# Expert preparation spread over nine steps, h kept whole, and the routing weights applied in the combination

## The chip, the cores and the metric

The kernel runs on one core of a Trainium2 chip. The metric is the device time of one execution in microseconds, as the median of several runs. The engines are TensorE (PE), VectorE (DVE), ScalarE (ACT) and GpSimd (POOL), which work in order, each through its own list of instructions, and SyncE (SP), whose list here holds nothing but DMA issues and waits.

## The reference

A conditional layer and then a mixture of experts, added to the input:

```python
w = weights[conditions]                          # (32, 64, 64) of 200 matrices
z = jnp.einsum('bct,bcd->bdt', x, w)             # x: (32, 64, 512)
h = z * rsqrt(mean(z * z, -1) + 1e-6) * rms_weight
ht = h.reshape(-1, 512)                          # 2048 tokens
probs = softmax(ht @ router_w)                   # 8 experts
topv, topi = top_k(probs, 2); topv = topv / topv.sum(-1)
g = einsum('td,edf->tef', ht, w_gate); u = einsum('td,edf->tef', ht, w_up)      # F = 256
moe = einsum('te,ted->td', w_dense, einsum('tef,efd->ted', silu(g) * u, w_down))
sh = silu(ht @ sw_gate) * (ht @ sw_up) @ sw_down
out = x + moe + sh
```

## The kernel before

The 2048 tokens are 16 tiles of 128 rows. Each float32 factor is split into two float16 parts, a high and a low one, and a product is three matmuls (`PARTS`).

**Prologue.** For each tile PE multiplies the block diagonal of two condition matrices with x (`condition`), ACT squares and sums (`square`), POOL makes the factor of the norm (`norm_factors`), ACT writes the high part of h (`normalise`) and DVE the low one (`h_low`). h lies in six slots (`HR = 6`). SP turns each tile by a DMA transpose into hT (`turn_h`) and, after each pair of tiles, stores the two to `h_rows` in HBM (`store_h`); a slot is written again when both have landed. PE computes the logits of tile i three pairs later (`route`).

**Steps.** Then follow N = 55 steps t. Steps 0 to 7 are the shared expert for tiles 0 to 7, steps 8 to 46 (R0 = 8, R1 = 47, NR = 39) are 39 routed steps of 128 gathered rows each, steps 47 to 54 the shared expert for tiles 8 to 15. In step t PE does `gate_up(t)` (12 matmuls of 512 columns), `down(t-2)` (6 matmuls) and `transpose_a(t-1)`; ACT does `silu_gate(t)`, `take_y(t-2)`, `scale_rows(t)`, `a_high(t-1)`; DVE does `gated(t)` and `a_low(t-1)`. The rows of a routed step come by an indirect DMA of POOL from `h_rows` (`gather`, four steps ahead), are transposed by a DMA of SP (`turn_rows`, three steps ahead), and its results are scattered to `y_rows` by POOL (`scatter`). Both kinds of rows lie in rings of four slots. PE reads the expert of a routed step from a table with `step_expert`, in `gate_up` after its waits and once more in `down`.

**Routing.** DVE picks the two experts of each token (`choose`), orders the experts by their load (`order_experts`, SP waits for it to load weights), places each token in a slot (`place_slots`), and marks for each token and slot its step, its row in the step, its number and its two weight parts (`mark_steps`, `mark_tokens`, `mark_weights`: four planes; `mark_rows`). PE inverts this with 32 matmuls (`invert`, in step 6) and DVE makes the tables for gather and scatter from the result (`slot_tables`). The routing weight is part of a routed row's scale, so `y_rows` holds weighted rows.

**Expert weights.** Three slots of `stage` (ST = 3) receive an expert's 1.5 MB in three DMAs (`load_expert`). Its preparation: sums of absolute values on ACT (`weight_sums`), the largest of down on DVE (`down_max`), `fold` on PE and `widest` on DVE, `spread` on PE and `weight_scale` on DVE (some 13 small instructions), high parts on ACT (`gate_up_high` for four chunks, `down_high`) and low parts on DVE (`gate_up_low`, `down_low`). Expert n is first needed in step 8 + 4(n-1), called need(n) here. Before, all is placed around `prep_at(n) = need(n) - 3`: the sums in step need-5, fold, widest, spread and weight_scale all in need-4, the parts in need-3 to need-2, `gate_up_low(n, 3)` in need-1, `down_high` in need, `down_low` in need+1. The load for a freed slot is issued in SP's step need+2 of the expert that was there, ahead of `turn_rows` of that step.

**Tail.** In steps 49 to 54 ACT issues the 16 loads of both expert results of a tile (`load_y`), POOL adds the two (`pair_up`), DVE adds them to the sums of x and the shared expert (`combine`, from step R1+3 on), and SP stores a tile.

Of the kernel before, what the change touches and what calls it, by code (L numbers as in the profile page):

```python
# [6 lines left out]
ALU = mybir.AluOpType  # L7
# [7 lines left out]
P = 128  # L15
# [13 lines left out]
def adaln_moe_kernel(nc, x, cond, cond_w, rms_w, router_w, w_gate, w_up, w_down, s_gate, s_up, s_down, out):  # L29
# [17 lines left out]
    HR = 6  # L47
# [12 lines left out]
    with ExitStack() as ctx:  # L60
# [18 lines left out]
        h = sb("h", [P, HR, 2 * D], F16)  # L79
# [5 lines left out]
        marks = ring[:, :, :, :].rearrange("p l s d -> p (l s d)")[:, 0:NM * 4 * NR].rearrange("p (m w t) -> p m w t", w=4, t=NR)  # L85
# [58 lines left out]
        top = sb("top", [P, TOP, NT])  # L144
        top16 = sb("top16", [P, 2, TOP, NT], F16)
# [28 lines left out]
        late = h[:, 4:HR, :].rearrange("p s d -> p (s d)").bitcast(F32)  # L174
# [5 lines left out]
        slot_w = sb("slot_w", [P, NR])  # L180
# [14 lines left out]
        pMarks = pL[:, 2 * NT * E + E:2 * NT * E + E + 4 * NR]  # L195
# [18 lines left out]
        h_stored = [sem(f"h_stored{s}") for s in range(HR // 2)]  # L214
        h_turned = [sem(f"h_turned{s}") for s in range(HR)]
# [21 lines left out]
        rank_ready = sem("rank_ready")  # L237
        order_ready = sem("order_ready")
# [23 lines left out]
        y_loaded = [sem(f"y_loaded{i}") for i in range(NT)]  # L262
        paired = sem("paired")
# [32 lines left out]

        def h_part(i, l):

            return h[:, i % HR, l * D:(l + 1) * D].rearrange("p (c d) -> p c d", c=DC)

# [21 lines left out]
        def _(sp):  # L322
# [26 lines left out]
            def turn_h(i):  # L349

                sp.wait_ge(h_ready, i + 1)
                sp.dma_start_transpose(hT[:, i], h[:, i % HR, :]).then_inc(h_turned[i % HR], 16)

            def store_h(b):

                sp.dma_start(h_rows[b * 2 * P:(b + 1) * 2 * P, :].rearrange("(i p) t -> p i t", p=P),
                             h[:, 2 * b % HR:2 * b % HR + 2, :]).then_inc(h_stored[b % (HR // 2)], 16)
# [31 lines left out]
            sp.wait_ge(cw_loaded[0], 32)  # L389
            load_x(1, 4, 8)  # L390
            load_shared()
            load_x(2, 8, NT)
            for b in range(NP):
                for i in (2 * b, 2 * b + 1):
                    turn_h(i)
                store_h(b)

            for t in range(N):
                if t == 1:
# [3 lines left out]
                    sp.wait_ge(gu_lo_ready, 1)  # L403
# [797 lines left out]
```

## Time and profile before

| | |
|---|---|
| median of 3 runs | 389.12 us (381.61, 389.12, 389.56) |
| the profiled execution | 383.41 us, its span 381.7 us |
| granted TensorE clock, mean | 0.902 of full |
| PE busy | 290.1 us (76%) |
| DVE busy | 225.3 us (59%) |
| ACT busy | 170.8 us (45%) |
| POOL busy | 141.4 us (37%) |
| DMA, bytes moved | 75.65 MB, mean 198 GB/s |

The span is from the first to the last instruction. Busy shares are means over the stages; matmuls are pipelined and their ends are modelled, so a busy PE isn't PE at its peak.

### The profile page before, as it was taken

The page shows a single profiled execution, that of the slowest core. Times are in us where ns is not written, and L with a number is a line of the kernel's source. Part 1 is how long each engine was busy: PE and PEld are TensorE (multiplying, and loading weights), DVE is VectorE, ACT ScalarE, POOL GpSimd, SP SyncE. Part 2 cuts the span into 40 slices and gives each one's busy share as a digit, 9 for nine tenths or more (in the row PEclk, how much of TensorE's full clock was granted, in tenths as well). Part 3 has the DMA queues.
Part 4 walks back from the last instruction along what each step waited for, and adds up shares of the span by engine and source line. Part 5 has one row for each costly group of instructions (what it writes and reads, how often), then busy time and mean ns, then how long its engine had stood idle before and what let it go on. Part 6 is the DMA issues. An engine that isn't in the chain of part 4 may idle for free.

```text
span 381.7 us, 5662 instructions
## 1 busy us (share of the span) xinstructions
PE 290.1 (76%) x1418; PEld 139.7 (37%) x1418; DVE 225.3 (59%) x655; ACT 170.8 (45%) x346; POOL 141.4 (37%) x152
## 2 busy tenths in 40 slices
PE   0667629677727878969787896878889979999950
PEld 0223324233412434434343342434444434544410
DVE  3246367986671584757576474755735414448866
ACT  1287442453340573756566374564634414433210
POOL 4576200010064353433344242442444422224980
PEclk9899657898985899999999998999999989999965
DMA  3899990850039389694939669364568998439997
GB/s 120 322 327 250 246 280 2 345 204 3 0 88 251 83 237 238 197 228 167 253 104 274 159 194 234 97 151 122 136 157 201 239 252 259 103 65 296 397 374 275
DMA packets 91821, 75.65 MB, mean 198 GB/s; under 512 B 70666, under 2 KB 70666, under 8 KB 91792
## 3 DMA queue, kind: packets, MB, share of 16 engines
q1 hardware_dynamic: 80688, 49.59, 50.0%
q0 software_dynamic: 6752, 17.31, 15.5%
q10 hardware_dynamic: 4352, 8.39, 5.9%
q8 instruction: 14, 0.23, 0.3%
q14 instruction: 15, 0.12, 0.1%
HBM read 41.72 MB, written 20.71 MB: 164 GB/s over the span
## 4 chain that ended last, share of the span: by engine, by line
PE 49%; DMA 16%; DVE 16%; issue 10%; POOL 4%; ACT 2%; SPq 1%; POOLq 0%; DVEq 0%; ACTq 0%
PE pG L1066 32%; PE pY L1095 10%; DMA W<-y_rows 4%; DMA ring<-ring 4%; DMA ring<-h_rows,from_rows 3%; DMA cw<-in_L_cond_weights_dram,cond_idx 3%; PE pT L1078 3%; DMA W<-h 2%; POOL cw L449 2%; DVE stage L830 2%; DVE a L794 2%; DVE amax L797 2%; PE pY L1033 2%; ACT silu L934 1%; DVE h L755 1%
## 5 line engine op out<-in xcount | busy, mean ns | idle before, releaser
L1066 PE MATMUL pG<-W,ring 128*128 (+1 forms) x564 | 140.3, 402 | 28.8 <-issue 26.3
L1095 PE MATMUL pY<-W,aT 128*128 (+1 forms) x330 | 84.4, 394 | 10.5 <-DVE aT L812 7.4
L1066 PEld LDWEIGHTS pG<-W,ring 128*128 128x128 f16 x564 | 57.5, 102 | 94.4 <-issue 45.6
L506 POOL DMA_INDIRECT y_rows<-y,to_rows x39 | 41.8, 1073 | 118.8 <-ACT y L959 118.8
L794 DVE SCALAR_TENSOR_TENSOR a<-pG,h,silu 128x256 f32<-128x256 f32 x39 | 18.9, 484 | 70.2 <-ACT silu L934 70.2
L934 ACT ACTIVATE silu<-pG,h 128x256 f32<-128x256 f32 x39 | 18.5, 473 | 81.2 <-PE pG L1066 75.8
L499 POOL DMA_INDIRECT ring<-h_rows,from_rows x39 | 40.6, 1042 | 37.0 <-DVE from_rows L783 26.2
L1095 PEld LDWEIGHTS pY<-W,aT 128*128 128x128 f16 x330 | 32.6, 100 | 53.4 <-issue 15.3
L959 ACT ACTIVATE y<-pY,y_scale 128x512 f32<-128x512 f32 x47 | 32.2, 686 | 37.3 <-PE pY L1095 35.0
L812 DVE TENSOR_TENSOR aT<-pT,aT 128x256 f16<-128x256 f32 x55 | 23.3, 423 | 34.5 <-ACT aT L948 34.4
L941 ACT ACTIVATE a_scaled<-a,r 128x256 f32<-128x256 f32 x55 | 27.5, 500 | 15.4 <-DVE r L801 15.0
L645 DVE SCALAR_TENSOR_TENSOR W<-stage,row_scl,W 128x512 f16<-128x512 f32 x36 | 27.3, 763 | 0.0
L492 POOL TENSOR_TENSOR y<-y,W 128x512 f32<-128x512 f32 x8 | 11.1, 1388 | 42.1 <-ACT y L959 42.0
L513 POOL TENSOR_TENSOR W<-W 128x512 f32<-128x512 f32 x16 | 21.9, 1371 | 11.1 <-DMA W<-y_rows 10.8
L1066 PE MATMUL pG<-W 128*128 128x512 f16 x96 | 25.9, 427 | 0.0
L918 ACT ACTIVATE W<-stage,row_scl 128x512 f16<-128x512 f32 x36 | 25.5, 715 | 0.0
L948 ACT ACTIVATE aT<-pT 128x256 f16<-128x256 f32 x55 | 20.4, 372 | 9.1 <-PE pT L1078 9.1
L797 DVE TENSOR_REDUCE amax<-a 128x1 f32<-128x256 f32 x55 | 23.1, 420 | 1.9
L1078 PEld LDWEIGHTS pT<-ident,a_scaled 128*128 128x128 f32 x110 | 21.1, 199 | 7.3 <-issue 0.9
L1078 PE MATMUL pT<-ident,a_scaled 128*128 128x128 f32 x110 | 22.9, 290 | 0.0
L934 ACT ACTIVATE silu<-pG,unscale 128x256 f32<-128x256 f32 x16 | 7.6, 473 | 28.6 <-PE pG L1066 28.6
L912 ACT ACTIVATE W<-stage 128x1024 f16<-128x1024 f32 x18 | 18.9, 1052 | 0.0
(170 smaller groups left out, 288.3 us busy)
## 6 DMA issues: line engine op xcount, KB each, us to landing
W<-y_rows ACTq DMA_DIRECT2D x16, 512.0 KB, 7.5
h_rows<-h SPq DMA_DIRECT2D x8, 512.0 KB, 3.8
stage<-in_L_ffn_w_gate_dram SPq DMA_DIRECT2D x8, 512.0 KB, 3.7
stage<-in_L_ffn_w_up_dram SPq DMA_DIRECT2D x8, 512.0 KB, 4.6
stage<-in_L_ffn_w_down_dram SPq DMA_DIRECT2D x8, 512.0 KB, 6.5
out_dram<-stage SPq DMA_DIRECT2D x16, 256.0 KB, 2.6
W<-in_x_dram SPq DMA_DIRECT2D x2, 1024.0 KB, 5.3
W<-in_x_dram SPq DMA_DIRECT2D x1, 2048.0 KB, 13.2
```

Of the source, the lines that this page charges most:

```text
L499: g_.indirect_dma_start(out=rows[:, s, :], out_offset=None, in_=h_rows, in_offset=IndirectOffsetOnAxis(ap=from_rows[:, t - R0:t - R0 + 1], ...
L506: g_.indirect_dma_start(out=y_rows, out_offset=IndirectOffsetOnAxis(ap=to_rows[:, t - R0:t - R0 + 1], axis=0), in_=y[:, t % RING, :], in_o ...
L645: ins = v.scalar_tensor_tensor(gu_chunk(W[:, n, 1, 0:GU], c), gu_chunk(stage[:, n % ST, 0:GU], c), row_scl[:, n % 2, c:c + 1], gu_chunk(W[ ...
L794: v.scalar_tensor_tensor(a[:, k, :], pG[k][:, F:2 * F], gate_scale(t), silu[:, k, :], ALU.mult, ALU.mult).then_inc(a_ready, 1)
L797: v.tensor_reduce(amax[:, k:k + 1], a[:, k, :], AX.X, ALU.max, apply_absolute_value=True).then_inc(row_scales, 1)
L918: sc.activation(gu_chunk(W[:, n, 0, 0:GU], c), gu_chunk(stage[:, n % ST, 0:GU], c), ACT.Copy, scale=row_scl[:, n % 2, c:c + 1]).then_inc(g ...
L934: sc.activation(silu[:, k, :], pG[k][:, 0:F], ACT.Silu, scale=gate_scale(t)).then_inc(silu_ready, 1)
L941: sc.activation(a_scaled[:, t % 2, :], a[:, t % 2, :], ACT.Copy, scale=r[:, t:t + 1]).then_inc(as_ready, 1)
L959: sc.activation(y[:, s, :], pY[t % 2][:, :], ACT.Copy, scale=y_scale[:, t:t + 1]).then_inc(y_ready, 1)
L1066: ins = t_.matmul(pG[t % 2][:, :].rearrange("p (m f) -> p m f", m=2), rows_of(t)[:, u * DC + c, :], gu_chunk(W[:, e, w, 0:GU], c), start=( ...
L1078: ins = t_.transpose(a_bank(t)[:, c * P:(c + 1) * P], chunks[:, c, :], ident[:, :])
L1095: ins = t_.matmul(pY[t % 2][:, :], aT[:, t % 2, u, c * P:(c + 1) * P], W[:, e, w, GU + c * D:GU + (c + 1) * D], start=(c == 0 and m == 0), ...
```

## The change

**h.** Ten tiles of h lie in the space of experts 1 and 2 in W (`h_early`), six in `h`, so no slot is written twice. SP issues all 16 transposes, then the stores of tiles 10 to 15, then those of tiles 0 to 9. ACT's sums of expert 1 and POOL's first gather wait for the early ones, the row marks and step tables for the others.

**Loads of the start.** The second quarter of x no longer waits for the first condition matrices; the shared expert's weights and the rest of x wait for the second pair of them.

**Preparation.** Sums of expert n in need-9 and need-8, fold and widest in need-6, spread and weight_scale in need-5, the high and low parts in need-4 to need-2, down_low in need-1 (experts 1 and 2 have steps of their own). The load for a freed slot comes two steps after down_low, in step need(n-3)+1, behind `turn_rows`. `step_scale` is chosen by the step's own group.

**PE.** The expert of step t+1 is read once, in step t behind `gate_up(t)`, and kept for `down`.

**Routing.** Two mark planes instead of four: the step and the step times the token number (from 1 on, so that 0 means an empty place); the second is made by POOL (`mark_tokens`). `place_slots` and `mark_steps` are in step 0, row marks in 1 and 2, `step_tables` in 3, `invert` and `slot_tables` in 4. `invert` has 39 columns per matmul instead of 156. The exponential (with ScalarE's table) is in step 3 instead of 1.

**Routing weights.** With p2 the exponential of the second logit less the first, ACT scales the second expert's rows by p2 (`scale_second`, from step R1+5 on, two per step and the rest after the loop), POOL adds the first's, and DVE's `combine` (from step R1+6 on) multiplies the sum by 1/(1 + p2) and adds it to `sums`.

```diff
+        h_early = W_all[:, 2 * WE:][:, 0:HE * 2 * D].rearrange("p (s d) -> p s d", d=2 * D)
+        h = sb("h", [P, HL, 2 * D], F16)
-        def prep_at(n):
-            return 5 + LEAST * (n - 1)
+        def need(n):
+            return R0 + LEAST * (n - 1)
+        def sums_at(n, m):
+            return (3, 5)[n - 1] + m * (n - 1) if n < 3 else need(n) - 9 + m
+        def fold_at(n):
+            return (4, 7)[n - 1] if n < 3 else need(n) - 6
+        def high_at(n, c):
+            return (5 if n == 1 else need(n) - 4) + (c + 1) // 2
+        def down_low_at(n):
+            return high_at(n, DC - 1) + 1
         def scales_of(t):
-            return min((t - 5) // LEAST + 1, E)
+            return min((t - R0) // LEAST + 1, E)
...
             load_x(0, 0, 4)
-            sp.wait_ge(cw_loaded[0], 32)
             load_x(1, 4, 8)
+            sp.wait_ge(cw_loaded[1], 32)
             load_shared()
             load_x(2, 8, NT)
-            for b in range(NP):
-                for i in (2 * b, 2 * b + 1):
-                    turn_h(i)
+            for i in range(NT):
+                turn_h(i)
+            for b in range(HE // 2, NP):
+                store_h(b)
+            for b in range(HE // 2):
                 store_h(b)
...
-                for n in range(1, NE - ST):
-                    if t == prep_at(n) + 5:
-                        load_expert(n + ST)
-                for g in range(4):
-                    if t == prep_at(E) + 5 + 2 * g:
-                        load_sums(g)
                 if R0 <= t + 3 < N:
                     turn_rows(t + 3)
+                for n in range(ST + 1, NE):
+                    if t == down_low_at(n - ST) + 2:
+                        load_expert(n)
+                for g in range(4):
+                    if t == down_low_at(E) + 2 + 2 * g:
+                        load_sums(g)
...
+            def mark_tokens():
+                pool.wait_ge(steps_marked, 1)
+                pool.wait_ge(const_ready, 10)
+                g_.tensor_tensor(marks[:, 1], marks[:, 0], along(token[:, :, :].rearrange("p k i -> p (k i)"), NR), ALU.mult
+                                 ).then_inc(marks_ready, 1)
             def pair_up(i):
-                pool.wait_ge(y_loaded[i], 16)
+                pool.wait_ge(second_scaled, i + 1)
...
-                v.tensor_tensor(sums[:, i, :], sums[:, i, :], y_mine[:, i, 0, :], ALU.add).then_inc(summed, 2)
+                v.scalar_tensor_tensor(sums[:, i, :], y_mine[:, i, 0, :], first_share[:, i:i + 1], sums[:, i, :],
+                                       ALU.mult, ALU.add).then_inc(summed, 1)
...
             def normalise(i):
                 b = i // 2
                 act.wait_ge(rstd_ready, b + 1)
-                if i >= HR:
-                    act.wait_ge(h_turned[i % HR], 16 * (i // HR))
-                    act.wait_ge(h_stored[b % (HR // 2)], 16 * (b // (HR // 2)))
...
+            def scale_second(i):
+                act.wait_ge(y_loaded[i], 16)
+                act.wait_ge(p2_ready, 1)
+                sc.activation(y_mine[:, i, 1, :], y_mine[:, i, 1, :], ACT.Copy, scale=p2[:, i:i + 1]).then_inc(second_scaled, 1)
...
+            e = [0] * (N + 1)
             for t in range(N + 2):
                 if t < N:
-                    gate_up(t)
+                    gate_up(t, e[t])
                 if t == 0:
                     ranks()
                 for n in range(1, NE):
-                    if t == prep_at(n) - 1:
+                    if t == fold_at(n):
                         fold(n)
-                if t == 6:
+                    if t == fold_at(n) + 1:
+                        spread(n)
+                if t == 4:
                     invert()
+                if t + 1 < N:
+                    e[t + 1] = step_expert(t + 1)
                 if t >= 2:
-                    down(t - 2)
-                for n in range(1, NE):
-                    if t == prep_at(n) - 1:
-                        spread(n)
+                    down(t - 2, e[t - 2])
```

## Rows read from the trace of the kernel before

**Rows 1.** Stretches: length, busy us of each engine (instructions), clock, DMA share, GB/s.

```profile
0.00:57.00 57.00, 28.91 (x231) 14.12 (x232) 26.59 (x76) 26.98 (x59) 25.98 (x50) 0.83 0.96 257
57.00:116.80 59.80, 40.11 (x219) 19.63 (x215) 44.14 (x125) 22.77 (x44) 11.33 (x10) 0.87 0.33 114
116.80:231.20 114.40, 95.53 (x416) 45.38 (x416) 71.14 (x225) 64.19 (x124) 44.68 (x41) 0.94 0.76 198
...
231.20:277.80 46.60, 38.69 (x166) 18.33 (x166) 28.20 (x90) 24.12 (x48) 16.92 (x17) 0.93 0.57 145
277.80:328.80 51.00, 48.20 (x220) 23.75 (x221) 19.48 (x63) 19.80 (x42) 17.68 (x18) 0.97 0.86 213
328.80:381.70 52.90, 38.64 (x176) 18.47 (x175) 35.73 (x78) 12.90 (x30) 24.81 (x19) 0.84 0.80 263
```

**Rows 2.** Timeline, group of steps 24 to 27, and two shared steps: start, us.

```profile
206.18 0.74 DVE L645 SCALAR_TENSOR_TENSOR W<-stage,row_scl,W 128x512 f16<-128x512 f32 x1
...
207.78 4.45 PE L1066 MATMUL pG<-W,ring 128*128 x12 [1.98 <-issue]
...
214.71 0.38 PE L1144 MATMUL pC<-apart,ones 3*128 3x3 f32 x2 [1.08 <-DVE apart L613]
...
216.02 2.76 PE L1066 MATMUL pG<-W,ring 128*128 x12 [0.50 <-issue]
...
231.20 1.12 PE L1066 MATMUL pG<-W,ring 128*128 x4 [1.99 <-issue]
...
341.18 2.75 PE L1066 MATMUL pG<-W,ring 128*128 128x512 f16 x12
...
345.30 2.75 PE L1066 MATMUL pG<-W,ring 128*128 128x512 f16 x12
```

**Rows 3.** DMA issues with median us to landing: 142.7 to 254.7, then 286 to 309.

```profile
stage<-in_L_ffn_w_down_dram SPq DMA_DIRECT2D x4, 512.0 KB, 6.9
...
ring<-ring SPq DMA_TRANSPOSE x21, 4.9
ring<-h_rows,from_rows POOLq DMA_INDIRECT x20, 4.6
...
ring<-h_rows,from_rows POOLq DMA_INDIRECT x5, 6.7
ring<-ring SPq DMA_TRANSPOSE x4, 9.5
```

**Rows 4.** Timeline of the prologue: SP's queue and PE.

```profile
33.62 0.58 SPq L356 DMA_DIRECT2D h_rows<-h  x1
...
34.25 3.69 SPq L352 DMA_TRANSPOSE W<-h  x2
...
42.17 3.78 PE L1033 MATMUL pY<-W,bd 128*128 128x512 f32 x4
```

**Rows 5.** Timeline of the shared steps: a table load, the gather's table, the first routed step.

```profile
65.95 1.28 ACT L994 ACT_TABLE_LOAD   x1
...
106.43 0.20 DVE L783 TENSOR_TENSOR from_rows<-second,pL 128x39 uint32<-128x39 f32 x1
...
116.77 5.30 PE L1066 MATMUL pG<-W,ring 128*128 x12 [9.10 <-issue]
```

**Rows 6.** The tail's timeline, then groups by line: busy us, mean ns, idle before.

```profile
345.96 1.26 POOL L513 TENSOR_TENSOR W<-W 128x512 f32<-128x512 f32 x1 [6.47 <-DMA W<-y_rows]
...
354.79 1.03 ACTq L987 DMA_DIRECT2D W<-y_rows  x2
...
358.99 4.29 POOL L513 TENSOR_TENSOR W<-W 128x512 f32<-128x512 f32 x3 [0.29 <-DMA W<-y_rows]
...
371.88 6.56 DVE L830 TENSOR_TENSOR stage<-stage,W 128x512 f32<-128x512 f32 x10
...
L830 DVE TENSOR_TENSOR stage<-stage,W 128x512 f32<-128x512 f32 x16 | 14.4, 942 | 0.0
...
L918 ACT ACTIVATE W<-stage,row_scl 128x512 f16<-128x512 f32 x36 | 25.5, 715 | 0.0
```

More of the change, by code:

```diff
@@ L777, in slot_tables @@
                 dve.wait_ge(inverse_ready, 1)
-                part = pMarks.rearrange("p (w t) -> p w t", t=NR)
-                v.tensor_scalar(missing[:, :], part[:, 0, :], float(-NONE), float(NONE), ALU.mult, ALU.add)
-                link(v.tensor_scalar(second[:, :], part[:, 1, :], 0.0, float(NT * P), ALU.is_lt, ALU.mult))
-                v.scalar_tensor_tensor(to_rows[:, :], part[:, 1, :], float(NT * P), missing[:, :], ALU.add, ALU.add)
+                link(v.tensor_copy(slot_mark[:, :], pMarks))
@@ L782, in slot_tables @@
+                v.tensor_scalar(second[:, :], slot_mark[:, :], 0.0, float(NT * P), ALU.is_lt, ALU.mult)
+                v.tensor_scalar(missing[:, :], slot_mark[:, :], 0.0, float(NONE), ALU.is_equal, ALU.mult)
+                link(v.scalar_tensor_tensor(taken_off[:, :], slot_mark[:, :], 0.0, slot_mark[:, :], ALU.is_gt, ALU.subtract))
                 link(v.tensor_tensor(second[:, :], second[:, :], missing[:, :], ALU.add))
-                v.tensor_tensor(from_rows[:, :], second[:, :], part[:, 1, :], ALU.add).then_inc(rows_table, 1)
@@ L784, in slot_tables @@
-                link(v.tensor_copy(slot_w[:, :], part[:, 2, :]))
-                link(v.tensor_tensor(slot_w[:, :], slot_w[:, :], part[:, 3, :], ALU.add))
+                v.tensor_tensor(from_rows[:, :], second[:, :], taken_off[:, :], ALU.subtract).then_inc(rows_table, 1)
+                v.scalar_tensor_tensor(to_rows[:, :], missing[:, :], float(NT * P), taken_off[:, :], ALU.add, ALU.subtract).then_inc(rows_table, 1)
             def gated(t):
@@ L868, in _ @@
-                if t == 3:
-                    mark_rows(1)
-                    weights()
-                    mark_weights(0)
-                if t == 4:
-                    mark_rows(2)
-                if t == 5:
-                    mark_weights(1)
-                    mark_rows(3)
-                if t == 6:
-                    slot_tables()
+                    if t == sums_at(n, 1):
+                        down_max(n)
+                    for c in range(DC):
+                        if t == high_at(n, c):
+                            gate_up_low(n, c)
@@ L1021, in _ @@
                         load_y(i)
+                if t >= R1 + 5:
+                    for i in (2 * (t - R1 - 5), 2 * (t - R1 - 5) + 1):
+                        scale_second(i)
+            for i in range(2 * (N + 1 - R1 - 5), NT):
+                scale_second(i)
         @block.tensor
@@ L1079, in transpose_a, with down @@
                 ins.then_inc(aT_ready, 1)
-            def down(t):
+            def down(t, e):
                 pe.wait_ge(alo_ready, t + 1)
```

158 lines of the change are left out of this document (72 added, 86 removed).

## The prediction

> **What bounds the kernel now.** I read the stretches first, because this kernel is a sequence of stages with different limits [rows 1]. Until 57.0 us the DMA engines are busy 0.96 of the time; from there to 116.8 us, the eight shared steps, they are nearly idle (0.33) and DVE is busy 44.1 of 59.8 us with the routing tables; in the routed steps 8 to 46 every engine is partly idle; from 328.8 us eight shared steps and the combination follow. PE is the engine that should set the pace of the steps, so the second view is PE in order of time [rows 2]. Where nothing disturbs it a step takes 345.30 - 341.18 = 4.12 us. A group of four routed steps, which is what one expert's preparation is spread over, should then take 16.5 us. It takes 114.4 / 5 = 22.9 us for steps 8 to 27 and 46.6 / 2 = 23.3 us for steps 28 to 35 [rows 1]. The rows show where the rest goes: gate_up(24) starts at 207.78 after 1.98 us that the view calls issue, and just ahead of it DVE ends the last gate_up_low of the expert at 206.9; then the spread of the next expert waits 1.08 us for DVE, the matmuls run 4.45 us for what takes 2.75 at the full clock, and gate_up(25) starts 8.24 us after gate_up(24). The next group starts at 231.20 with the same 1.99 us [rows 2]. So one step in four pays for a wait on weights that were finished one step too late, for a fold and spread inside one step, and for a clock that falls after these gaps.
>
> **The prologue, 0 to 57.0 us.** SP issues two transposes and one store per pair of tiles: 3.69 us for the two transposes and 0.58 us for the store between them [rows 4]. PE, which is in order, starts the last two condition matmuls at 42.17 only after the routes of tiles 6 and 7, which wait for these transposes. The change puts all eight stores (0.58 us each, 4 MB) behind all sixteen transposes and takes away ACT's waits for free h slots. By the time of tiles 6 and 7 three stores less are ahead (1.7 us of SP), and the transposes no longer share a full DMA (share 0.96) with stores. I take 1.7 us plus about the same again for the traffic: **-3.5 us**, bounds -6 (two more such gains) and 0 (the transposes' own issue, 16 x 1.85 = 29.5 us, could be the limit, and it stays). The stores are not free: 4 MB of them now stand between the last transpose and the first expert load. That stretch has an idle DMA (0.33), which is the cover.
>
> **The shared steps 0 to 7, 57.0 to 116.8 us.** Two waits in a row end it: DVE writes from_rows at 106.43, and then gather, transpose and semaphores take until gate_up(8) at 116.77, PE being idle for 9.10 us of that [rows 5]. The change removes from DVE the split routing weights and two mark planes, gives the token plane to GpSimd, and makes the tables in step 4 instead of 6. By counting through the steps, I place from_rows near 90 us on the old clock instead of 106.4, so the gathers are no longer last. But DVE's remaining list up to step 4 is denser than before (ordering, placing and marking all stand in step 0), the exponential's table load of 1.28 us [rows 5], and another to go back, move from step 1, where ACT had slack, to step 3, in front of expert 1's sums, and step 5 carries a scale of the weights, a high part and the sums of expert 2 ahead of a_high. What is late next is gate_up_low(1,3), in step 7, which gate_up(8) waits for. Of the 9.1 us I count 3.5 as gained: **-3.5 us**. Bounds: -12 (the whole gap and three table operations' worth) to +2 (the token product on GpSimd, which no row shows, holds DVE and costs up to one such add, 1.3 us [rows 6], twice).
>
> **Steps 8 to 27, five groups, 114.4 us.** The change takes away three things in each group: the wait for gate_up_low(n,3), now two steps ahead of its use; the wait of spread(n), now a step after fold(n); and one of two expert reads per routed step, the other now standing ahead of down. That would be 22.9 - 16.5 = 6.4 us, all of it. What stands against it: DVE is busy 71.1 / 5 = 14.2 us and ACT 64.2 / 5 = 12.8 us in a group [rows 1], in a group of 16.5 that is 0.86 and 0.78, and both are in-order engines with fixed places between matmuls. And the DMA engines are busy 0.76 x 114.4 / 5 = 17.4 us per group; without an expert load it is 0.57 x 46.6 / 2 = 13.3 us. 17.4 is more than 16.5: the transfers, whose bytes the change leaves alone, become the floor. How steps go with full DMA is seen where the sums are loaded: there a gather takes 6.7 us and a transpose 9.5 us to land, against 4.6 and 4.9 us in the middle [rows 3]. These two, the scatter's and gather's issue (some 2.4 us) have to fit into four steps: 18.6 / 4 = 4.65 us per step under full DMA, 3.0 us at the usual latencies. I take a group as 19 us, near the 18.6: 95 us, **-19 us**. Bounds 17.4 (-27) and 21 (-9).
>
> **Steps 28 to 35, two groups, 46.6 us.** No expert is loaded here. DMA needs 13.3 us per group; DVE's and ACT's places are left as the limit. 18 us per group: **-10.5 us**, bounds 16.5 (-13.5) and 20 (-6.5).
>
> **Steps 36 to 46, 51.0 us.** The preparation is over in both kernels, the four loads of the sums fall into the same steps, one step earlier and behind the transposes. DMA share is 0.86 already. **-1 us**, bounds -4 and +3.
>
> **From gate_up(47) on, 52.9 us.** Here the change adds: sixteen scalings of the second expert's rows on ACT, each of the size of the 128x512 activation, 0.715 us [rows 6], ahead of the sixteen adds on GpSimd. Before, GpSimd starts its first add at 345.96, as soon as the first load has landed. After, the first scaling stands at the end of ACT's step 52, that is behind the loads that end at 355.82, so the first add starts near 357. ACT then gives two per step (4.12 us) until step 55, eight in all; the other eight adds start near 371. GpSimd takes 4.29 us for three adds with one add of DVE among them, so 1.43 each, and DVE's adds take 0.942 us on average, but 0.656 us where ten of them run after GpSimd is done [rows 6]: the two hold each other up. With one combination for each add, the last eight take 8 x 1.7 = 14 us, to 385; four combinations of 0.7 are left. On the old clock the last combination ends near 388, where it was 378.4. Against that, DVE's steps 50 to 54 lose their combinations and no longer wait for GpSimd, which I count as 1.5 us. **+8 us**, bounds +1 (GpSimd catches up with the loads, as it nearly did before) and +12. The Trainium skill ("SBUF — State Buffer", Who interferes with whom) says that a VectorE instruction with two SBUF inputs and a GpSimd instruction that reads SBUF exclude each other for the whole instruction. By that rule the combination stays in conflict although it is another operation now, and each of the last tiles would cost 1.27 + 0.74 = 2.0 us, which is 2.4 us more in all than my sum has; the trace agrees in kind, and with its 1.43 us for an add the conflict is less than the whole.
>
> **The sum.** -3.5 - 3.5 - 19 - 10.5 - 1 + 8 = -29.5 us. The span of 381.7 becomes 352.2; the profiled execution took 383.4, 1.7 more, so 353.9. The runs before lie between 381.6 and 389.6 with the median at 389.1, 5.7 above the profiled one, and I carry less than half of that, since I don't know which of the two values the new kernel falls on: **356 us**.
>
> **Rivals.** (A) the forecast, some 347 to 366 us, chance 0.53. (B) The DMA becomes the bound in full: the bytes are the same, the ring has four slots, and each transpose stands behind 1.5 MB of weights on SP's queue. For it: 17.4 us of 16.5; against it: nearly a quarter of DMA time is free now. A group stays at 21 us, (21 - 19) x 5 + 4 = 14 us more: 370 us, chance 0.2. (C) The engines fit: groups at 17.4 and 16.5 us and a tail at +2: 356 - 8 - 3 - 6 = 339 us. For it: steps 50 to 54 run at 4.12 us with ACT, DVE and DMA all in use. Chance 0.17. (D) The change doesn't do what it says in its first part: the sums of expert 1 wait for the early stores and for a load that stands behind all of them, so step 3 to 5 slip by the 4 MB. The share of 0.33 speaks against it. Some 8 us more, 364 us, chance 0.05. (E) Slower than before, by one mechanism: an expert's load is now issued at step need-11 and its sums stand at need-9, ahead of ACT's own work for the step, where the load had five steps before. The slack is two steps and a gate_up, 2 x 4.12 + 2.75 = 11.0 us, against 6.9 us for the last third of the load to land [rows 3], 9.5 if it fares as the transposes beside the sums do. Every us beyond 11 is paid by ACT, and by silu, the rows' scaling and the take of y behind it, five times (experts 4 to 8). From a landing of 11 + (389.1 - 356) / 5 = 17.6 us on nothing is gained, and from 11 + (397 - 356) / 5 = 19.2 us the kernel is over 2% slower, 397 us and more. Chance 0.03; the remaining 0.02 is small losses everywhere, near 384.
>
> **How the numbers follow.** The predicted time is that of (A). 340 to 373 us takes in (A), (B), (D) and the upper half of (C). A measurement of this kernel tells about 2% from no change, 7.8 us, so faster means below 381.3: (A) to (D), less a little for their tails, 0.93; the same 0.04; slower 0.03.
>
> **What would show it.** Prologue: the last transpose issued with no store ahead of it, and gate_up(0) near 53.5. Shared steps: from_rows near 87, gate_up(8) near 110, and the idle time ahead of it on gate_up_low, not on a gather. Routed steps: no 1.98 us ahead of each fourth gate_up, a clock at 1.0, groups of 19 and 18 us, DMA share about 0.92 in steps 8 to 27. If the groups are 17, my DMA term was wrong; if they are 21 with landings of 8 us and more, (B). Tail: first add of GpSimd some 28 us after gate_up(47), and the end some 61 us after it, with adds and combinations alternating. If the sums wait for loads on ACT, (E). What would make the prediction wrong most easily is the size of the DMA floor and of the tail.

## The result

| | median | runs | profiled execution |
|---|---|---|---|
| before | 385.37 us | 381.37 to 389.56 (4) | 383.41, span 381.7 |
| changed | 363.0 us | 357.44 to 366.28 (4) | 366.28, span 364.5 |

The ratio is 0.939, with a 95% interval of 0.924 to 0.953. Executions of one kernel fall into a fast and a slow state; the ratios are those of the fast ones, and the profile below is of the slowest of the four executions, a slow one (span 364.5 us at a mean clock of 0.894; the two fast ones 355.6 and 359.1 us at 0.911 and 0.906), so it is 5 to 9 us longer than those.

The stretches of the changed kernel, cut at the same steps as [rows 1] (gate_up of steps 0, 8, 28, 36 and 47); the columns are the same:

```profile
0.00:53.80 53.80, 27.45 (x231) 13.83 (x232) 26.68 (x76) 26.92 (x59) 25.94 (x50) 0.82 0.83 203
53.80:109.60 55.80, 39.88 (x220) 18.83 (x216) 38.22 (x119) 24.40 (x47) 15.38 (x12) 0.86 0.64 216
109.60:210.60 101.00, 90.86 (x418) 44.34 (x419) 69.29 (x224) 61.83 (x121) 41.37 (x39) 0.95 0.84 201
...
210.60:251.50 40.90, 36.05 (x165) 17.54 (x163) 26.13 (x86) 23.45 (x46) 16.79 (x16) 0.92 0.86 172
251.50:301.70 50.20, 45.83 (x223) 23.10 (x223) 20.08 (x68) 20.28 (x45) 18.41 (x18) 1.00 1.00 228
301.70:364.50 62.80, 37.80 (x176) 18.23 (x173) 40.54 (x78) 22.64 (x46) 26.76 (x19) 0.80 0.68 222
```

| stretch | before | changed | difference | forecast |
|---|---|---|---|---|
| prologue | 57.0 | 53.8 | -3.2 | -3.5 |
| steps 0 to 7 | 59.8 | 55.8 | -4.0 | -3.5 |
| steps 8 to 27 | 114.4 | 101.0 | -13.4 | -19 |
| steps 28 to 35 | 46.6 | 40.9 | -5.7 | -10.5 |
| steps 36 to 46 | 51.0 | 50.2 | -0.8 | -1 |
| from step 47 on | 52.9 | 62.8 | +9.9 | +8 |
| span | 381.7 | 364.5 | -17.2 | -29.5 |

Four of the six terms came out within 2 us. The two that missed are the routed steps with preparation in them, and they missed by 10.4 us together. The next views show why, and how the tail went. The first is the chain that the prediction called rival (E): an expert's load on SP's queue and its sums on ACT. Waits of the changed kernel, total us, times, longest:

```profile
ACT W L920 <- DMA stage<-in_L_ffn_w_down_dram: 14.8, 4, 5.5
```

The kernel before has no such line. The largest of the four is expert 8's, in order of time (its load belongs to SP's step 25, its sums to ACT's step 27; the first line is turn_rows(28)):

```profile
202.90 1.23 SPq L397 DMA_TRANSPOSE ring<-ring  x1
...
205.38 0.35 SPq L371 DMA_DIRECT2D stage<-in_L_ffn_w_gate_dram  x1
...
210.59 2.75 PE L1081 MATMUL pG<-W,ring 128*128 x12
...
214.92 1.06 ACT L920 ACTIVATE W<-stage 128x1024 f16<-128x1024 f32 x1 [5.49 <-DMA stage<-in_L_ffn_w_down_dram]
...
217.91 2.74 PE L1109 MATMUL pY<-W,aT 128*128 x6 [4.57 <-DVE aT L832]
...
220.87 2.37 PE L1081 MATMUL pG<-W,ring 128*128 x6
```

gate_up(25) starts at 197.73 and gate_up(28) at 210.59. SP issues the load 7.65 us after gate_up(25), because turn_rows(28), which now stands ahead of it, waits for its gather until 202.85 and then takes 1.23 us to issue; the last third of the weights lands 9.5 us after the load's first issue; ACT stands 5.49 us in step 27 with take_y and the scaling of the rows behind the sums; a_low is late by as much, down(26) waits 4.57 us, its matmuls run at the lower clock (2.74 us instead of 1.46), and gate_up(29) starts 10.28 us after gate_up(28) instead of 4.12.

Not all of the miss is this. The first group, steps 8 to 11, took 22.4 us where 19 was forecast, and it takes 22.4 us in load_early (below) too, where hardly anything waits for a load. Its lines in the changed kernel:

```profile
108.68 0.75 DVE L680 SCALAR_TENSOR_TENSOR W<-stage,row_scl,W 128x512 f16<-128x512 f32 x1 [0.25 <-ACT W L926]
...
109.63 4.45 PE L1081 MATMUL pG<-W,ring 128*128 x12 [2.83 <-issue]
...
120.28 1.47 PE L1109 MATMUL pY<-W,aT 128*128 128x512 f16 x6 [1.67 <-DVE aT L832]
...
125.96 1.47 PE L1109 MATMUL pY<-W,aT 128*128 x6 [1.29 <-DVE aT L832]
```

gate_up(8) starts 0.2 us behind DVE's gate_up_low(1,3) and, after 2.83 us of idle time, runs 4.45 us instead of 2.75; the next two downs wait 1.67 and 1.29 us for a_low.

The last is the tail. Three lines answer to [rows 6]: GpSimd's first two adds, which wait for the first scalings, its last twelve, and DVE's combinations:

```profile
329.29 2.50 POOL L548 TENSOR_TENSOR W<-W 128x512 f32<-128x512 f32 x2 [16.99 <-ACT W L1001]
...
337.72 18.82 POOL L548 TENSOR_TENSOR W<-W 128x512 f32<-128x512 f32 x12 [1.25 <-ACT W L1001]
...
343.96 16.44 DVE L850 SCALAR_TENSOR_TENSOR stage<-W,first_share,stage 128x512 f32<-128x512 f32 x13
```

GpSimd starts 27.6 us after gate_up(47) (forecast 28), having waited 16.99 us for ACT, and then needs 1.57 us for an add in the mean of twelve, and DVE 1.26 us for a combination in the mean of thirteen. Where the two engines alternate, adds of 1.71 us beside combinations of 1.75 us, a pair takes 1.67 us; alone an add takes 1.27 us and a combination 0.74.

### The profile page after: what moved, and what is told of

It reads as the page before. It is cut to its first block, busy times and chain, and to the rows that moved or that the text cites. A ratio compares the mean times of both kernels' runs of the same rounds, so it can differ in the third digit from the quotient of the medians.

```text
span 364.5 us, 5559 instructions
## 1 busy us (share of the span) xinstructions
PE 277.9 (76%) x1418; PEld 135.9 (37%) x1418; DVE 220.9 (61%) x649; ACT 179.5 (49%) x362; POOL 144.6 (40%) x153
## 4 chain that ended last, share of the span: by engine, by line
PE 35%; DMA 23%; issue 13%; DVE 11%; POOL 6%; ACT 5%; SPq 4%; ACTq 1%; DVEq 0%; POOLq 0%
PE pG L1081 19%; PE pY L1109 11%; DMA stage<-in_L_ffn_w_down_dram 8%; DMA ring<-ring 6%; DMA ring<-h_rows,from_rows 4%; DMA cw<-in_L_cond_weights_dram,cond_idx 4%; DVE stage L850 4%; PE pC L1049 2%; POOL y L520 2%; POOL ring L527 2%; PE pT L1093 2%; SPq L397 1%; POOL cw L477 1%; SPq L367 1%; ACT y L967 1%
## 5 line engine op out<-in xcount | busy, mean ns | idle before, releaser
L1081 PE MATMUL pG<-W,ring 128*128 (+1 forms) x564 | 133.4, 388 | 7.2 <-DMA ring<-ring 4.4
L1109 PE MATMUL pY<-W,aT 128*128 (+1 forms) x330 | 87.6, 405 | 26.4 <-DVE aT L832 25.6
L1081 PEld LDWEIGHTS pG<-W,ring 128*128 128x128 f16 x564 | 56.7, 101 | 66.7 <-issue 13.2
L534 POOL DMA_INDIRECT y_rows<-y,to_rows x39 | 39.5, 1013 | 104.1 <-ACT y L967 104.1
L1109 PEld LDWEIGHTS pY<-W,aT 128*128 128x128 f16 x330 | 32.4, 102 | 68.6 <-issue 23.9
L832 DVE TENSOR_TENSOR aT<-pT,aT 128x256 f16<-128x256 f32 x55 | 23.4, 425 | 55.3 <-ACT aT L956 55.0
L527 POOL DMA_INDIRECT ring<-h_rows,from_rows x39 | 43.0, 1103 | 17.1 <-issue 10.4
L815 DVE SCALAR_TENSOR_TENSOR a<-pG,h,silu 128x256 f32<-128x256 f32 x39 | 18.8, 482 | 32.5 <-ACT silu L942 32.5
L942 ACT ACTIVATE silu<-pG,h 128x256 f32<-128x256 f32 x39 | 18.4, 471 | 37.4 <-PE pG L1081 37.4
L949 ACT ACTIVATE a_scaled<-a,r 128x256 f32<-128x256 f32 x55 | 27.6, 501 | 18.6 <-DVE r L822 18.1
L548 POOL TENSOR_TENSOR W<-W 128x512 f32<-128x512 f32 x16 | 23.8, 1517 | 20.4 <-ACT W L1001 20.4
L680 DVE SCALAR_TENSOR_TENSOR W<-stage,row_scl,W 128x512 f16<-128x512 f32 x36 | 26.2, 752 | 2.0 <-ACT W L926 2.0
L920 ACT ACTIVATE W<-stage 128x1024 f16<-128x1024 f32 x18 | 18.9, 1053 | 14.8 <-DMA stage<-in_L_ffn_w_down_dram 14.8
L1093 PEld LDWEIGHTS pT<-ident,a_scaled 128*128 128x128 f32 x110 | 21.9, 199 | 9.0 <-issue 1.9
L1081 PE MATMUL pG<-W 128*128 128x512 f16 x96 | 24.5, 410 | 0.0
L520 POOL TENSOR_TENSOR y<-y,W 128x512 f32<-128x512 f32 x8 | 10.1, 1263 | 29.3 <-ACT y L967 29.2
L956 ACT ACTIVATE aT<-pT 128x256 f16<-128x256 f32 x55 | 20.3, 368 | 1.4 <-PE pT L1093 1.4
L850 DVE SCALAR_TENSOR_TENSOR stage<-W,first_share,stage 128x512 f32<-128x512 f32 x16 | 20.1, 1316 | 0.0
## 6 DMA issues: line engine op xcount, KB each, us to landing
W<-in_x_dram SPq DMA_DIRECT2D x1, 2048.0 KB, 12.3
```

Source lines behind the costliest of these rows:

```text
L527: g_.indirect_dma_start(out=rows[:, s, :], out_offset=None, in_=h_rows, in_offset=IndirectOffsetOnAxis(ap=from_rows[:, t - R0:t - R0 + 1], ...
L534: g_.indirect_dma_start(out=y_rows, out_offset=IndirectOffsetOnAxis(ap=to_rows[:, t - R0:t - R0 + 1], axis=0), in_=y[:, t % RING, :], in_o ...
L548: g_.tensor_tensor(y_mine[:, i, 0, :], y_mine[:, i, 0, :], y_mine[:, i, 1, :], ALU.add).then_inc(paired, 1)
L680: ins = v.scalar_tensor_tensor(gu_chunk(W[:, n, 1, 0:GU], c), gu_chunk(stage[:, n % ST, 0:GU], c), row_scl[:, n % 2, c:c + 1], gu_chunk(W[ ...
L832: v.tensor_tensor(aT[:, t % 2, 1, :], a_bank(t), aT[:, t % 2, 0, :], ALU.subtract).then_inc(alo_ready, 1)
L850: v.scalar_tensor_tensor(sums[:, i, :], y_mine[:, i, 0, :], first_share[:, i:i + 1], sums[:, i, :], ALU.mult, ALU.add).then_inc(summed, 1)
```

## The experiments

Stages in us of every kernel's profiled execution, and the four-step groups from step 8 on. Between kernels that are alike there, steps 36 to 46 take 46.1 to 52.1 us, steps 0 to 7 53.9 to 57.5 and the prologue 53.4 to 55.7; steps 8 to 35 take 126.8 to 131.2 us in those with early loads, and 132.2 to 141.9 in the changed kernel, old_tail and no_scale. No difference inside that is read. Each kernel was timed beside the kernel before, whose median was then 383.6 us (load_early, load_late, old_tail, no_scale), 382.8 (read_twice, spread_same_step, stores_between, best) or 387.1 (the other three), so medians of different groups compare to about 4 us only.

| kernel | median (runs) | span | prologue | 0-7 | 8-27 | 28-35 | 36-46 | tail | groups from steps 8, 12, 16, 20, 24, 28 |
|---|---|---|---|---|---|---|---|---|---|
| before | 385.4 | 381.7 | 57.0 | 59.8 | 114.4 | 46.6 | 51.0 | 52.9 | 26.0 21.7 21.7 21.7 23.4 23.5 |
| changed | 363.0 | 364.5 | 53.8 | 55.8 | 101.0 | 40.9 | 50.1 | 62.8 | 22.4 23.6 17.4 18.6 19.0 24.0 |
| load_early | 353.2 (348.3 to 353.8) | 351.9 | 53.8 | 55.8 | 92.5 | 34.3 | 52.1 | 63.4 | 22.4 17.8 17.7 17.5 17.1 17.4 |
| load_late | 385.2 (380.7 to 390.0) | 379.0 | 53.5 | 56.5 | 116.7 | 43.0 | 46.1 | 63.3 | 20.7 24.4 26.2 21.6 23.8 26.1 |
| old_tail | 350.4 (344.3 to 353.7) | 342.5 | 55.1 | 56.5 | 96.0 | 36.2 | 46.6 | 52.1 | 20.7 20.2 18.8 17.4 18.9 19.3 |
| no_scale | 350.6 (347.8 to 357.0) | 347.8 | 54.3 | 57.5 | 99.6 | 34.3 | 49.1 | 53.0 | 20.7 20.3 18.8 18.7 21.1 17.4 |
| read_twice | 362.9 (362.0 to 367.4) | 360.5 | 55.5 | 53.9 | 101.4 | 38.1 | 48.4 | 63.3 | 24.7 19.3 18.4 20.5 18.4 19.0 |
| spread_same_step | 362.4 (357.8 to 367.4) | 360.2 | 55.7 | 54.2 | 100.3 | 36.3 | 49.2 | 64.5 | 23.9 19.1 19.1 19.1 19.1 19.1 |
| stores_between | 356.6 (353.8 to 359.5) | 352.0 | 57.9 | 56.3 | 94.2 | 34.3 | 46.4 | 62.8 | 22.4 17.8 17.4 19.6 17.0 17.4 |
| exp_in_step1 | 352.2 (349.0 to 355.6) | 349.2 | 55.1 | 53.5 | 93.6 | 34.3 | 48.2 | 64.5 | 22.4 17.8 18.9 17.0 17.5 17.4 |
| tokens_on_dve | 354.9 (353.1 to 355.5) | 353.6 | 53.7 | 56.6 | 97.3 | 33.9 | 48.9 | 63.2 | 20.7 17.8 21.9 18.7 18.2 17.0 |
| best | 345.7 (344.2 to 347.9) | 346.1 | 54.1 | 56.4 | 94.2 | 34.3 | 50.4 | 56.8 | 22.4 18.2 18.4 18.2 17.0 17.4 |
| best_late_combine | 346.7 (344.7 to 352.5) | 342.9 | 53.4 | 55.5 | 93.7 | 34.3 | 48.9 | 57.1 | 22.4 17.8 18.1 18.4 17.0 17.4 |

**load_early** and **load_late**: the expert loads one step earlier or later.

```diff
-                    if t == down_low_at(n - ST) + 2:
+                    if t == down_low_at(n - ST) + 1:     # load_late: + 3
```

> The changed kernel with the loads of experts 4 to 8 issued one step earlier on SP's queue (step down_low+1 instead of down_low+2), nothing else. In the changed kernel's profile (span 364.5) ACT stood 14.8 us in front of the sums of four experts. Theory 1, the load is issued too late for its sums (rival E of the prediction, in part): one step is 4.2 us, waits of 4.2, 2.4, 2.7 and 5.5 us shrink to 0, 0, 0 and 1.3, span 351 us (349 to 354). Theory 2, the DMA engines are the floor and the waits only show where their lack is felt: the waits move to transposes and gathers, span 360 to 365.

> The changed kernel with the same five loads one step later (down_low+3). Theory 1: every one of the five waits grows by a step of 4.2 us, also that of expert 5, which had none but little slack: some 20 us more, span 384 (380 to 389). Theory 2, full DMA is the bound: the same bytes in the same time, span within 5 us of 364.5.

The wait line of load_early and of load_late:

```profile
ACT W L920 <- DMA stage<-in_L_ffn_w_down_dram: 0.7, 1, 0.7
```

```profile
ACT W L920 <- DMA stage<-in_L_ffn_w_down_dram: 31.2, 5, 7.4
```

One line of the source moves the waits from 14.8 to 0.7 and to 31.2 us, and the span from 364.5 to 351.9 (expected 351) and to 379.0 (expected 384). In the runs load_early takes 0.914 (0.900 to 0.929) of the kernel before, and each of its four runs is below each of the changed kernel's; load_late has given back the whole gain: 1.006 (1.001 to 1.010). The rival, full DMA as the bound, falls by the same two runs. A stretch of equal length of the changed kernel and of load_early (columns as above):

```profile
132.00:200.00 68.00, 60.84 (x282) 29.70 (x281) 47.62 (x161) 44.08 (x86) 27.71 (x27) 0.95 0.99 227
```

```profile
132.00:200.00 68.00, 66.69 (x323) 33.28 (x321) 54.25 (x179) 50.10 (x99) 32.19 (x31) 1.00 1.06 254
```

In the same 68 us load_early does 323 matmuls instead of 282, moves 254 GB/s instead of 227, and its granted clock is 1.00 instead of 0.95. Its landings in that stretch (median us):

```profile
stage<-in_L_ffn_w_down_dram SPq DMA_DIRECT2D x4, 512.0 KB, 8.0
...
ring<-ring SPq DMA_TRANSPOSE x16, 4.0
ring<-h_rows,from_rows POOLq DMA_INDIRECT x15, 7.7
```

A gather takes 7.7 us, more than in [rows 3], but a transpose only 4.0; the two and 2.4 us of issue are 14.1 us, within a group of 17.5. What a group of 17.5 us is made of is seen in steps 28 to 35 of load_early, where no expert is loaded:

```profile
202.00:236.40 34.40, 33.82 (x166) 16.93 (x166) 26.02 (x87) 22.79 (x45) 16.51 (x16) 1.00 0.80 182
```

PE is busy 33.82 of 34.40 us at a DMA share of 0.80, and the two groups take 17.4 and 16.9 us. With a share of 1.06 PE is as busy, and the groups take 17.1 to 17.8. So the length of a group is PE's own work here (four steps of 4.11 us, the matmuls of fold and spread, and some tenths of waiting for a_low), and not the DMA engines' 17.4 us.

**old_tail** and **no_scale**: the combination as it was (this leaves the routing weights out), and the combination as changed without ACT's scaling (this leaves the second expert's factor out). The edit of the latter; old_tail adds the plain `tensor_tensor` from step R1+3 on:

```diff
-                pool.wait_ge(second_scaled, i + 1)
+                pool.wait_ge(y_loaded[i], 16)
...
-                if t >= R1 + 5:
-                    for i in (2 * (t - R1 - 5), 2 * (t - R1 - 5) + 1):
-                        scale_second(i)
-            for i in range(2 * (N + 1 - R1 - 5), NT):
-                scale_second(i)
```

> The changed kernel with the combination as it was: no scaling on ACT, the add of GpSimd as soon as a pair has landed, the plain add of DVE from step R1+3 on. It leaves the routing weights out. If the weights in the combination cost the tail its 9.9 us (62.8 us from gate_up(47) on, against 52.9 before), the tail is 53 us and the span 354.5 (353 to 357). Rival: the tail is longer because the loads of the results fare worse in the faster kernel: 60 us or more, span 362 to 365.

> The changed kernel with only the scaling on ACT left out, so that GpSimd adds as soon as a pair has landed; DVE's combination stays a multiply-add from step R1+6 on. It leaves out the second expert's factor. Theory 1, the tail waits because GpSimd starts 17 us later and then alternates with DVE: GpSimd is done about when the steps end, twelve combinations of 0.7 us are left, tail 55 us, span 357. Theory 2, the multiply-add itself is the slow part (1.32 us on average in the changed kernel against 0.94 of the add): tail 60 us or more, span over 362.

The tails are 52.1 and 53.0 us. The cost of the weights in the combination, 9.9 us, is thus the scaling on ACT, at its place in ACT's list, and what it does to GpSimd's start (9.8 us, changed kernel against no_scale); the multiply-add in the place of the add costs 0.9 us at most. no_scale, first add of GpSimd and the combinations behind the steps:

```profile
311.62 2.61 POOL L548 TENSOR_TENSOR W<-W 128x512 f32<-128x512 f32 x2 [6.20 <-DMA W<-y_rows]
...
335.00 10.04 DVE L850 SCALAR_TENSOR_TENSOR stage<-W,first_share,stage 128x512 f32<-128x512 f32 x13
```

The same 13 combinations that take 16.44 us beside GpSimd take 10.04 us where GpSimd is nearly done. (The spans of these two kernels fell below what was expected because steps 8 to 35, which are the changed kernel's, took 132.2 and 133.9 us and not 141.9: the waits for expert loads are 13.2 and 12.8 us in five pieces, none over 3.7 us, where the changed kernel has 14.8 in four, one of 5.5 with a lower clock behind it.)

**read_twice** and **spread_same_step**, both with the early loads: PE's expert reads, or the place of spread, as before the change.

```diff
                 if t >= 2:
                     pe.wait_ge(a_ready, t - 1)
+                e = step_expert(t)
...
                     pe.wait_ge(y_ready, t - 1)
+                e = step_expert(t)
...
-                if t + 1 < N:
-                    e[t + 1] = step_expert(t + 1)
```

```diff
-                    if t == fold_at(n) + 1:
-                        spread(n)
...
+                for n in range(1, NE):
+                    if t == fold_at(n):
+                        spread(n)
```

> The kernel with the early loads, with PE reading the expert as before the change: in gate_up behind its waits and again in down. The kernel before lost 1.98 us ahead of each fourth gate_up, of which 0.9 us lay behind DVE's last instruction. If the reads cost what I put down to them, a routed step of this kernel gets 0.2 to 0.4 us longer: groups of 17.5 us become 18.3 to 19, span 359 to 366. Rival: the reads are hidden behind the matmuls in PE's queue as soon as nothing waits ahead of them: groups within 0.3 us, span 352 to 354.

> The kernel with the early loads, with spread(n) back in the step of fold(n), behind down. DVE's widest then stands between two PE instructions of one step: a wait of about 1.1 us for each expert as in the kernel before, and a lower clock behind it where the gap is long. If that is the cost, steps 8 to 36 take 6 x 1.1 to 6 x 2.5 us more, span 358 to 367. Rival: with the weights early there is slack for it in the step, span 352 to 354.

Against load_early, steps 8 to 35 take 139.5 - 126.8 = 12.7 us more with the reads back and 136.6 - 126.8 = 9.8 us more with spread back; against the slowest of the kernels with early loads (131.2) it is 8.3 and 5.4 us. The runs agree: 0.950 (0.944 to 0.957) and 0.943 (0.935 to 0.950) of the kernel before, against 0.914 (0.900 to 0.929). What the read costs is seen at gate_up(8), which waits for DVE's gate_up_low in both kernels. load_early, then read_twice:

```profile
108.61 0.75 DVE L680 SCALAR_TENSOR_TENSOR W<-stage,row_scl,W 128x512 f16<-128x512 f32 x1 [0.25 <-ACT W L926]
109.57 4.45 PE L1081 MATMUL pG<-W,ring 128*128 x12 [2.83 <-issue]
```

```profile
107.38 0.75 DVE L680 SCALAR_TENSOR_TENSOR W<-stage,row_scl,W 128x512 f16<-128x512 f32 x1 [0.25 <-ACT W L926]
109.39 4.45 PE L1082 MATMUL pG<-W,ring 128*128 x12 [3.89 <-issue]
...
197.70 2.54 PE L1082 MATMUL pG<-W,ring 128*128 x11 [1.05 <-issue]
```

The matmuls start 0.2 us behind DVE's last write where the read stands ahead of the wait, and 1.26 us behind it where the read stands behind. The last line is gate_up(25) of read_twice: the transpose that it needs had landed 1.35 us before it starts. read_twice puts the read behind the waits and adds a second one in down; which of the two costs more wasn't tried. The next two lines are spread_same_step, the wait for DVE's widest and the clock behind it (transposes in 0.51 us instead of 0.39):

```profile
186.37 0.38 PE L1158 MATMUL pC<-apart,ones 3*128 3x3 f32 x2 [1.15 <-DVE apart L648]
186.68 0.51 PE L1093 MATMUL pT<-ident,a_scaled 128*128 128x128 f32 x2
```

With spread back every group takes 19.1 us, from step 12 to step 31. So of the 34.2 us by which load_early beats the kernel before in these steps, 8 to 13 are the reads and their place and 5 to 10 the spread; the rest, 11.7 us by difference and if the parts add up, would be gate_up_low and what the parts share, which wasn't tried alone.

**stores_between**, with the early loads: each store behind the transposes of its pair again, all h kept.

```diff
-            for i in range(NT):
-                turn_h(i)
-            for b in range(HE // 2, NP):
-                store_h(b)
-            for b in range(HE // 2):
-                store_h(b)
+            for b in range(NP):
+                for i in (2 * b, 2 * b + 1):
+                    turn_h(i)
+                store_h(b)
```

> The kernel with the early loads, with each store of h again behind the two transposes of its pair, all h still kept. If moving the stores bought the prologue's 3.2 us, gate_up(0) goes from 53.8 back to 57 us and the expert loads find an empty DMA again; span 353 to 356. Rival: the gain came from ACT no longer waiting for free slots of h; gate_up(0) stays at 54 us and the span at 350 to 352.

The prologue is 57.9 us, 2.2 more than the longest of the kernels with the stores behind, and 0.9 more than before; gate_up(8) starts at 114.2 us, in the other kernels with early loads at 108.6 to 110.5. So keeping all h gave nothing that can be seen by itself, and nor did the loads of the start, which this kernel has as changed; it is the order on SP's queue that gave the gain. In 30 to 54 us, stores_between first, then load_early:

```profile
30.00:54.00 24.00, 14.47 (x169) 7.84 (x165) 16.56 (x37) 17.75 (x39) 9.99 (x23) 0.84 1.10 248
```

```profile
30.00:54.00 24.00, 13.89 (x186) 7.96 (x185) 16.49 (x38) 16.37 (x35) 9.09 (x21) 0.74 0.85 157
```

The DMA share falls from 1.10 to 0.85 and the median issue of a transpose on SP from 1.6 to 1.3 us. The medians of the runs, 356.6 against 353.2, point the same way.

**exp_in_step1** and **tokens_on_dve**, with the early loads.

```diff
-                if t == 3:
+                if t == 1:                # exp_in_step1
                     act.wait_ge(margin_ready, 1)
```

```diff
-            mark_tokens()                 # POOL's call; the same product becomes DVE's
...
                 if t == 2:
+                    mark_tokens()         # tokens_on_dve
                     mark_rows(2)
```

> The kernel with the early loads, with the exponential and its two table loads back in step 1. In step 3 they stand ahead of expert 1's sums and of silu(4): 1.28 + 0.22 + 1.28 us, and fold(1) waits for the sums. If that is on the path, steps 0 to 7 get 1.5 to 2.8 us shorter (55.8 to 53 or 54), span 349 to 350.5. Rival: DVE's list up to step 4 is the path and ACT has slack there: steps 0 to 7 unchanged within 0.5 us.

> The kernel with the early loads, with the token plane made by DVE in step 2 instead of by GpSimd beside step 1. GpSimd's product took 2.27 us and a y_scale of DVE beside it 1.22 us instead of 0.14; DVE would need 1.45 us. If DVE's list bounds steps 0 to 4, the move costs 1.45 - 1.1 = 0.4 us, span 352 to 353. Rival: GpSimd's product was the free part and DVE pays the full 1.45 us or more, steps 0 to 7 at 57.3 us.

Both are inconclusive: steps 0 to 7 take 53.5 and 56.6 us, and kernels that are alike there take 53.9 to 57.5. The ratios to the kernel before, 0.911 (0.898 to 0.924) and 0.919 (0.911 to 0.928) against 0.914 (0.900 to 0.929), don't tell more. DVE's own product took 1.50 us.

**best** and **best_late_combine**: early loads, and a tail that starts sooner.

```diff
+            # load_y moved from ACT to SP, behind turn_rows, steps R1+2 to R1+7
...
-                if t >= R1 + 5:
-                    for i in (2 * (t - R1 - 5), 2 * (t - R1 - 5) + 1):
+                if t >= R1 + 3:
+                    for i in (2 * (t - R1 - 3), 2 * (t - R1 - 3) + 1):
                         scale_second(i)
...
-                if t >= R1 + 6:
-                    combine(t - R1 - 6)
+                if t >= R1 + 4:           # best_late_combine: R1 + 8
+                    combine(t - R1 - 4)
```

> The kernel with the early loads, and a tail that starts sooner: the loads of the results are issued by SP behind its transposes instead of by ACT (steps 49 to 54), ACT scales two tiles per step from step R1+3 = 50 instead of 52, and DVE combines from step R1+4. If the tail was long because GpSimd's adds started late (no scaling: 53.0 us against 62.8), GpSimd starts near 19 us after gate_up(47), has twelve tiles done when the steps end, and the tail is 53 to 55 us, span 342 to 346. Rival: the exclusion of DVE and GpSimd is what counts, now moved into the steps: PE's last steps get longer and the tail stays at 59 us or more, span over 347.

> The early loads and the early scaling (tail 56.8 us in the kernel before this one), but with DVE's combinations held back to step R1+8, so that only one of them falls into the steps. In the other kernel the steps 50 to 54 took 4.55 us, each with one combination that ran 1.47 us beside GpSimd, against 4.12 undisturbed. If keeping the two engines apart is worth more than the earlier work, the steps are back at 4.2, GpSimd needs 1.27 us for each add, and fifteen combinations of 0.7 us follow the steps: 1.8 to 2.5 us gained at the steps, some 3 us lost behind them, span 346 to 348. Rival: everything behind the steps is bound by GpSimd anyway, span 343 to 345.

The tail is 56.8 and 57.1 us instead of 62.8 to 64.5, with all sixteen scalings in it; the 53 to 55 us expected of best were missed by 2 us. About 6 of the 9.9 us were thus the late place of the scalings and of what hangs on them, not their work. The loads, the scalings and the combinations moved together, so what each part gives isn't shown. best, GpSimd's first add, 18.5 us after gate_up(47), and best_late_combine's, with what follows the steps:

```profile
307.81 2.49 POOL L559 TENSOR_TENSOR W<-W 128x512 f32<-128x512 f32 x2 [7.83 <-ACT W L1004]
```

```profile
304.30 2.50 POOL L559 TENSOR_TENSOR W<-W 128x512 f32<-128x512 f32 x2 [7.83 <-ACT W L1004]
...
320.75 12.26 POOL L559 TENSOR_TENSOR W<-W 128x512 f32<-128x512 f32 x8 [1.60 <-ACT W L1004]
...
325.79 14.39 DVE L861 SCALAR_TENSOR_TENSOR stage<-W,first_share,stage 128x512 f32<-128x512 f32 x15
```

Holding the combinations back gives fewer of them beside GpSimd (six instead of nine) and more of them behind it (ten instead of seven); the two tails come out even. The 4.55 us that the expectation takes for the steps of best is the distance of its combinations, and of GpSimd's pairs of adds; PE's gate_ups 47 to 54 are 4.11 us apart in both. The span of best_late_combine, 342.9 us, is that of the rival, but its tail isn't shorter; the difference lies in stages in which the two kernels are alike. best is the fastest kernel measured with a tight interval: 0.904 (0.898 to 0.909) of the kernel before, best_late_combine 0.900 (0.888 to 0.912), which is no difference between the two.

## Why the prediction was right, and where it was not

The median, 363.0 us, lies inside 340 to 373, and the signs of all six parts were as forecast. Rival (A) came with a part of rival (E) in it, which had a chance of 0.03: without the late loads the kernel takes 353.2 us, 2.8 from the forecast. That it is so near is partly luck, as the groups of steps were shorter and the first group and the tail longer than forecast. By its own steps:

- **Prologue**: -3.2 against -3.5 us (other kernels with the stores behind have -1.3 to -3.6), and stores_between shows that the mechanism was SP's order and the stores' traffic. The transposes' own issue, which I took to stay, fell from 1.7 to 1.3 us in the median.
- **Steps 0 to 7**: gate_up(8) at 109.6 (forecast near 110), from_rows about 86 (near 87). The idle time ahead of gate_up(8), 2.83 us, ends with DVE's gate_up_low(1,3), as forecast, not with a gather. Kernels that are alike there give -2.3 to -5.9 us, so the size says little, and which of the moved parts takes what is open.
- **Steps 8 to 35**: here two steps of the prediction failed, in opposite directions. The first is the size of a group. I took 19 and 18 us from the DMA engines' need of 17.4 us and from landings beside the sums; load_early does the groups from step 12 on in 17.1 to 17.8 us with a share of 1.06, and the two without expert loads in 17.4 and 16.9 at 0.80. These are nearly the groups of rival (C), 17.4 and 16.5. The DMA floor was no floor: PE is busy 98% of steps 28 to 35, so the 17.4 us of the DMA engines met PE's own time by chance. The 18.6 us I built from gather and transpose landings under load was too much, because in this part transposes land in 4.0 us, not in 9.5. Only the first group was longer, 22.4 us, by gate_up(8) at the lower clock and by two waits for a_low; I had taken all five groups as equal. In the changed kernel the clock of steps 8 to 27 was 0.95 and the share 0.84, where I had forecast 1.0 and 0.92.

  The second is the chance of (E). I had its arithmetic, a slack of 11.0 us between the load's step and the end of the sums' gate_up, but compared it with the landing alone, 6.9 to 9.5 us, and gave the mechanism 0.03. What the load also has to wait for is its own place on SP behind turn_rows: 7.65 + 9.5 = 17.2 us for expert 8, 6.2 beyond the slack, of a step that was 6.2 us too long. For expert 4 the load stands in step 10 and the sums in step 11, one step apart; that was in the diff and I didn't work it out. (E) never made the kernel slower, but it took 14.8 us of waits; load_early is 15.1 us shorter in steps 8 to 35 of the profiled executions and 9.8 us in the medians, and load_late shows that one step more takes the whole gain.
- **Steps 36 to 46**: -0.8 against -1 us, which says little: kernels alike there take 46.1 to 52.1 us.
- **Tail**: +9.9 against +8 us, by the mechanism forecast: first add at 27.6 us (28), the end at 62.8 (61). A pair of add and combination took 1.67 us (1.7), and five combinations were left behind the last add (four). The last combination ends 58.7 us after gate_up(47), where the sum gives 59.2 less the 1.5 that DVE's steps 50 to 54 were to give back; gate_ups 47 to 54 are 4.11 us apart in both kernels. Behind it 4.1 us pass to the end instead of 3.2. The exclusion that the Trainium skill ("SBUF — State Buffer", Who interferes with whom) states for a VectorE instruction with two SBUF inputs beside a GpSimd instruction is seen for the multiply-add as for the add: up to 1.75 us against 0.74 where GpSimd is done. It is not the whole of both: 1.27 + 0.74 would be 2.0 us for a pair, and the trace has 1.67.

The predicted span was 12.3 us too short; 10.4 of these are the two routed stretches, 1.9 the tail.

## What to carry to other kernels

Price a transfer from its place in the issuing queue, not from its issue: what stands ahead of it there waits for something too, and that wait has to be added to the landing before it is compared with the slack. When a preparation is spread over more steps to free its consumer, check the other end, the load that feeds it; here one step in one condition was worth 9.8 us in the medians, as much as the expert reads. And a scaling that looks free on an idle engine costs what it delays: 0.7 us each on ACT became 10 us because GpSimd's chain started later and then ran beside DVE's, and about 6 of them came back when loads, scalings and combinations were placed earlier. A time that agrees with a floor doesn't show the floor: look at a stretch where that engine has less to do.

## What the runs showed of the hardware

- With PE's register read behind the waits of gate_up, the matmuls start 0.86 us (kernel before) to 1.26 us (read_twice) behind the DVE write that they wait for; with the read ahead of them it is 0.2 us. With the reads back, the groups from step 12 on get 0.7 to 3.0 us longer.
- The DMA share can stand at 1.06 for 68 us while PE's granted clock is 1.00; there a share near 1 was no sign that the transfers bound the kernel. In steps 41 to 43 of the changed kernel gate_up does wait for transposes (share of the stretch 1.00), in total, times, longest:

```profile
PE pG L1081 <- DMA ring<-ring: 4.4, 3, 2.4
```

- GpSimd multiplies 128x1248 float16 in 2.27 us where DVE needs 1.50, and a 128x1 product of DVE beside it took 1.22 us instead of 0.14.

```profile
66.95 2.27 POOL L542 TENSOR_TENSOR ring<-ring,token 128x1248 f16<-128x1248 f16 x1 [20.70 <-DVE ring L780]
68.02 1.22 DVE L824 TENSOR_TENSOR y_scale<-q,unscale 128x1 f32<-128x1 f32 x1
```
